# The loop of a transformer kernel's first stage is cut at another place on TensorE: ahead of a quad's second V projection instead of behind it

## The chip, the cores and the metric

The kernel runs on one core of a Trainium2 chip. The metric is the time of one execution in device microseconds (us). The kernel before was timed in three executions; one further execution was recorded by the hardware profiler, and every row below comes from that one.

## What is computed

Cut to what matters here, the reference does this for a batch of 128 sequences of 64 rows by 1024 columns:

```
y   = expert_mix(cond)[b] @ x[b] + agg_bias[b]        # 64x64 mixing matrix per batch entry
qkv = y @ w_qkv.T + b_qkv                              # 1024 -> 3 * 512
out = softmax(causal(k @ q.T)) @ v @ w_o.T + b_o       # 8 heads of 64
x   = x + out
x   = x + scale * (conv9(x) + context) @ (2 * kernel - 1)
```

All products are made in float32 quality from a high and a low part of each operand, three products for one (high with high, high with low, low with high).

## The kernel before

Two batch entries make a pair (128 rows), two pairs a quad, so there are 32 quads. The first stage carries each quad from x to the attention values; the second stage makes the output projection, the convolution and the last product. Every engine has its own program, written out in order by hand, and the programs meet only through semaphores. Nothing reorders the work.

In the first stage each engine runs `step(r, c)` once for each quad q = 2r + c. On TensorE (`pe`) a step makes, for quad q:

- four Q and K parts, `qk_part(q, 0..3, slot)`, of 48 products of 256 columns each (line L1317), from `y_hi` and `y_lo`;
- two V parts, `v_part(q, 0, slot)` and `v_part(q, 1, slot)`, of 24 products of 512 columns each (L1327), one for each pair of the quad;
- the scores of both pairs, `score` (L1344), 16 small float32 products of 64 by 64 a pair, which the engine runs as 32 matmuls, and ahead of each pair a `nop` (L1338) that carries the waits;
- between them, mixing of x for quad q + 1 (`mix_x`, L1296) and attention values of quad q - 1 (`values`, L1359).

`slot` is the half of `y_hi` and `y_lo` that the quad uses; it is the quad's parity. `at(r, c, d)` gives the quad, the loop index and the slot of the step d further on. A product of the large parts is two instructions, a weight load (the rows of the engine PEld) and the matmul (PE).

`run_steps` runs quads 0 and 1 as straight code, quads 2 to 29 in a hardware loop of two steps a turn (`Fori`, L91), which makes 14 turns and takes its backward branch 13 times, and quad 30 as straight code. Quad 31 is the closing step, written out behind it. The body of the loop is code that is the same in every turn; its branch is at its end. In the second stage a loop of 27 turns (L336) runs one quad a turn.

In the kernel before the order at a turn's end on TensorE is: scores of both pairs of quad q, `v_part(q, 1)`, the loop's branch, `qk_part(q + 1, 0)`.

Of the kernel before, what the change touches and what calls it, by code (L numbers as in the profile page):

```python
# [18 lines left out]
QUADS = PAIRS // 2  # L19
# [55 lines left out]
def live(t, steps=PAIRS):  # L75
    return not isinstance(t, int) or 0 <= t < steps


def at(r, c, d):
    r2, c2 = r + (c + d) // 2, (c + d) % 2  # L80
    return 2 * r2 + c2, r2, c2


def pair(q, e):
    return 2 * q + e, q, e


def run_steps(eng, step, first, loop_from, loop_to, last):
    for s in range(first, loop_from):
        step(s // 2, s % 2)  # L90
    with eng.Fori(loop_from // 2, loop_to // 2) as r:  # L91
        step(r, 0)
        step(r, 1)
    for s in range(loop_to, last + 1):
        step(s // 2, s % 2)
# [65 lines left out]
def build(nc, x, cond, fside, w0, b0, w1, b1, w2, b2, experts, bias_k,  # L161
# [203 lines left out]
    with whole, nc.Block() as block:  # L365
# [867 lines left out]
        def _(pe):  # L1233
# [49 lines left out]
            def mix_x(t, r, c):  # L1283
                if isinstance(t, int) and t == 0:
                    for b in range(2):
                        pe.wait_ge(mix_out[b], MIXES // 2)
                pe.wait_ge(x_in[c], 16 * (r + 1))
                pe.wait_ge(mix_in[c], 32 * (r + 1))
                if live(t - 1):
                    pe.wait_ge(y_added, 2 * t)  # L1290
                pe.nop(nofuse=True)
                for h in range(HC):
                    for half in range(2):
                        for b in range(2):
                            cols = slice(h * P + SEQ * half, h * P + SEQ * half + SEQ)
                            last = pe.matmul(y_ps[b][SEQ * half:SEQ * half + SEQ, h * SEQ:(h + 1) * SEQ], x_sb[rows_of(b), c, cols],  # L1296
                                             mix_sb[rows_of(b), c, :], start=True, stop=True)
                            if h == HC - 1 and half == 1:
                                last.then_inc(y_acc, 1)

            def bank_ready(q, i):
                if isinstance(q, int) and q == 0:
                    pe.wait_ge(wt_lo, min(4 * (i + 1), 2 * FT) if i < 4 else 2 * FT)
                    pe.wait_ge(chain_dve, 16)
                if not isinstance(q, int) or 6 * q + i >= 2:
                    pe.wait_ge(qkv_out, 6 * q + i - 1)

            def qk_part(q, i, slot):
                if i == 0:
                    pe.wait_ge(y_low, 4 * (q + 1))  # L1310
                bank_ready(q, i)
                for half in range(2):
                    cols = slice((2 * i + half) * P, (2 * i + half + 1) * P)
                    n = 0
                    for h in range(HC):
                        for w, y in ((wqk_hi, y_hi), (wqk_hi, y_lo), (wqk_lo, y_hi)):
                            last = pe.matmul(qkv_ps[i % 2][:, half * 2 * P:(half + 1) * 2 * P], w[:, h, cols], y[:, slot, h, :],  # L1317
                                             start=(n == 0), stop=(n == 3 * HC - 1))
                            n += 1
                last.then_inc(qkv_acc, 1)  # L1320

            def v_part(q, e, slot):
                bank_ready(q, 4 + e)
                n = 0
                for h in range(HC):
                    for y, w in ((y_hi, wv_hi), (y_hi, wv_lo), (y_lo, wv_hi)):
                        last = pe.matmul(qkv_ps[e][:, :], y[:, slot, h, e * P:(e + 1) * P], w[:, h, :],  # L1327
                                         start=(n == 0), stop=(n == 3 * HC - 1))
                        n += 1
                last.then_inc(qkv_acc, 1)  # L1330
# [33 lines left out]
            def product(bank, left, right, fresh):  # L1364
                n = 0
                for a in range(2):
                    for v, w in ((vals_hi, wo_hi), (vals_hi, wo_lo), (vals_lo, wo_hi)):
                        last = pe.matmul(bank[:, :], v[:, left, a, :], w[:, right, a, :], start=(fresh and n == 0),  # L1368
                                         stop=(n == 5), skip_group_check=True)
                        n += 1  # L1370
                last.then_inc(out_acc, 1)

            def out_first(q):

                if isinstance(q, int) and q == 0:
                    pe.wait_ge(wo_low, WO_POOL.index(B11) + 1)
                    pe.wait_ge(bands_low, 2)
                pe.wait_ge(vals_low, 4 * q + 1)
                if live(q - 1):
                    pe.wait_ge(x1_added, 7 * q)  # L1380
                product(chain_ps, A11, B11, True)
                if isinstance(q, int) and q == 0:
                    pe.wait_ge(wo_low, WO_POOL.index(B21) + 1)
                product(plain_ps, A12, B21, True)
                if isinstance(q, int) and q == 0:
                    pe.wait_ge(wo_low, WO_POOL.index(T1) + 1)
                    pe.wait_ge(qkv_out, 6 * QUADS - 1)
                pe.wait_ge(vals_low, 4 * q + 2)
                product(pair_ps, S1, T1, True)
                if isinstance(q, int) and q == 0:  # L1390
                    pe.wait_ge(wo_low, WO_POOL.index(T2) + 1)
                pe.wait_ge(x1_added, 7 * q + 1)
                product(chain_ps, S2, T2, False)
# [19 lines left out]
            def turn_wo(*phases):  # L1413
                for n in phases:
                    pe.wait_ge(wo_in[n % 2], 16 * (n // 2 + 1))
                    if n == 0:
                        pe.wait_ge(wt_lo, 2 * FT)
                    if n >= 2:
                        pe.wait_ge(wo_copied, n - 1)
                    for a in range(HP):  # L1420
                        last = pe.transpose(vo_ps[n % 2][:, a * P:(a + 1) * P], wo_rows[n % 2][:, a * P:(a + 1) * P], ident[:, :])
                    last.then_inc(wo_turned, 1)

            def turn_bands():
                pe.wait_ge(padded, 1)
                pe.wait_ge(y_added, 2 * PAIRS)
                for d in range(2):
                    for q in range(PH):
                        first = 7 + PH * d - q
                        last = pe.transpose(band_ps[d][:, q * SEQ:(q + 1) * SEQ],  # L1430
                                            conv_pad[:, first:first + PH, :].rearrange("o k i -> o (k i)"), ident[0:SEQ, 0:SEQ])
                    last.then_inc(bands_turned, 1)

            def step(r, c, closing=False):
                q, _, slot = at(r, c, 0)
                early = isinstance(q, int) and q == 0
                if live(q, QUADS):
                    qk_part(q, 0, slot)
                    qk_part(q, 1, slot)
                if live(q + 1, QUADS):  # L1440
                    mix_x(*pair(q + 1, 0))
                if closing:
                    turn_bands()
                if live(q, QUADS):
                    qk_part(q, 2, slot)
                if early:
                    turn_wo(0, 1)
                if live(q, QUADS):
                    qk_part(q, 3, slot)
                if early:  # L1450
                    turn_wo(2, 3)
                if live(q - 1, QUADS):
                    values(*pair(q - 1, 0))
                if live(q + 1, QUADS):
                    mix_x(*pair(q + 1, 1))
                if live(q, QUADS):
                    v_part(q, 0, slot)
                if early:
                    turn_wo(4, 5)
                if live(q - 1, QUADS):  # L1460
                    values(*pair(q - 1, 1))
                if live(q, QUADS):
                    score(*pair(q, 0))
                    score(*pair(q, 1))
                    v_part(q, 1, slot)
                if early:
                    turn_wo(6, 7)

            def convolve(t, r, c):
                if isinstance(t, int) and t == 0:  # L1470
# [31 lines left out]
            def quad(q):  # L1502
# [10 lines left out]
                feed(*at(q, 0, 1))  # L1513

            run_setup(gate, turn_tile, step)
            run_steps(pe, step, 0, LOOP, ENDS, LAST - 1)
            step((QUADS - 1) // 2, 1, True)
            out_first(0)
            out_second(0)
            out_third(0)  # L1520
# [40 lines left out]
```

## Time and profile before

| | us |
|---|---|
| median of three executions | 2296.28 |
| their lowest and highest | 2294.94, 2298.42 |
| the profiled execution | 2290.2 |
| its span, from the first to the last instruction of the program | 2288.0 |
| TensorE busy in the span | 2236.7 (98%) |
| VectorE, GpSimd, ScalarE busy | 1355.6, 974.0, 403.4 |

A matmul's end in the profile is modelled, so that rows of products overlap: the time from one start to the next is what a product takes of the engine. "Idle" in a row counts from the end of the row before. Rows of an engine whose name ends in q (PEldq) are those of its sequencer, which decodes the instructions ahead of the engine: branches, waits and register work.

### The profile page before, as it was taken

The page shows a single profiled execution, that of the slowest core. Times are in us where ns is not written, and L with a number is a line of the kernel's source. Part 1 is how long each engine was busy: PE and PEld are TensorE (multiplying, and loading weights), DVE is VectorE, ACT ScalarE, POOL GpSimd, SP SyncE. Part 2 cuts the span into 40 slices and gives each one's busy share as a digit, 9 for nine tenths or more (in the row PEclk, how much of TensorE's full clock was granted, in tenths as well). Part 3 has the DMA queues.
Part 4 walks back from the last instruction along what each step waited for, and adds up shares of the span by engine and source line. Part 5 has one row for each costly group of instructions (what it writes and reads, how often), then busy time and mean ns, then how long its engine had stood idle before and what let it go on. Part 6 is the DMA issues. An engine that isn't in the chain of part 4 may idle for free.

```text
span 2288.0 us, 53586 instructions
## 1 busy us (share of the span) xinstructions
PE 2236.7 (98%) x20966; PEld 1999.7 (87%) x20966; DVE 1355.6 (59%) x2072; ACT 403.4 (18%) x699; POOL 974.0 (43%) x606
## 2 busy tenths in 40 slices
PE   6999999999999999999999979999999999999999
PEld 5999999999999898989999868888888888888887
DVE  4456565666656565657565675555555655555554
ACT  3111111111111111111111222222222222222211
POOL 1543434343434343434434444444444444444432
PEclk9999999999999999999999999999999999999999
DMA  6321212121212222221211257777777777777773
GB/s 205 135 84 62 90 60 88 56 87 65 86 67 80 72 76 76 71 81 66 86 61 70 86 161 203 199 206 206 189 202 196 192 197 196 200 190 195 204 198 123
DMA packets 183769, 295.37 MB, mean 129 GB/s; under 512 B 30692, under 2 KB 113636, under 8 KB 183524
## 3 DMA queue, kind: packets, MB, share of 16 engines
q1 hardware_dynamic: 183596, 292.62, 43.8%
q8 instruction: 162, 2.65, 0.5%
q14 instruction: 11, 0.09, 0.0%
HBM read 172.74 MB, written 119.80 MB: 128 GB/s over the span
## 4 chain that ended last, share of the span: by engine, by line
PE 93%; DMA 2%; DVE 2%; POOL 1%; issue 1%; SPq 1%; ACT 0%; DVEq 0%; POOLq 0%
PE qkv_ps L1317 30%; PE qkv_ps L1327 15%; PE qkv_ps L1497 10%; PE vo_ps L1497 10%; PE y_ps L1368 9%; PE score_ps L1479 8%; PE qkv_ps L1368 3%; PE y_ps L1296 3%; PE vo_ps L1359 2%; PE score_ps L1344 1%; POOL xb L630 1%; DMA x<-xb_d 0%; DVE probs_t L1043 0%; DVE vals_lo L1064 0%; DVE x L1078 0%
## 5 line engine op out<-in xcount | busy, mean ns | idle before, releaser
L1317 PE MATMUL qkv_ps<-y_lo,wqk_hi 128*128 128x256 f32 x2048 | 575.4, 281 | 7.9 <-issue 7.9
L1317 PE MATMUL qkv_ps<-y_hi,wqk_hi 128*128 128x256 f32 x2048 | 579.1, 283 | 1.3 <-POOL y_lo L621 1.2
L1317 PE MATMUL qkv_ps<-y_hi,wqk_lo 128*128 128x256 f32 x2048 | 575.2, 281 | 0.0
L1317 PEld LDWEIGHTS qkv_ps<-y_hi,wqk_lo 128*128 128x128 f32 x2048 | 385.9, 188 | 9.1 <-issue 9.1
L1317 PEld LDWEIGHTS qkv_ps<-y_hi,wqk_hi 128*128 128x128 f32 x2048 | 385.8, 188 | 6.1 <-POOL y_lo L621 1.5
L1317 PEld LDWEIGHTS qkv_ps<-y_lo,wqk_hi 128*128 128x128 f32 x2048 | 385.8, 188 | 1.1
L706 POOL TENSOR_TENSOR conv_lo<-conv,conv_hi 128x512 fp32r<-128x512 f32 x128 | 176.2, 1399 | 394.0 <-ACT conv_hi L862 394.0
L621 POOL TENSOR_TENSOR y_lo<-y_sum,y_hi 128x512 fp32r<-128x512 f32 x128 | 176.1, 1398 | 283.2 <-ACT y_hi L790 283.2
L613 POOL TENSOR_TENSOR scores<-scores,masked 128x512 f32<-128x512 f32 x64 | 82.6, 1291 | 470.4 <-DVE scores L1007 470.4
L630 POOL TENSOR_TENSOR xb<-x_sb,bo_sb 128x1024 f32<-128x1024 f32 x64 | 253.0, 3952 | 6.8 <-DMA xb_d<-xb 6.8
L1043 DVE STREAM_TRANSPOSE probs_t<-scores 32x256 f32<-32x256 f32 x512 | 223.3, 436 | 9.6
L698 POOL TENSOR_TENSOR win_lo<-win,win_hi 128x1032 fp32r<-128x1032 f32 x64 | 161.2, 2518 | 122.8 <-ACT win_hi L853 122.8
L1327 PE MATMUL qkv_ps<-wv_hi,y_hi 128*128 128x512 f32 x512 | 206.6, 404 | 0.0
L1497 PE MATMUL qkv_ps<-signs,conv_hi 128*128 128x512 f32 x512 | 200.7, 392 | 5.6 <-POOL conv_lo L706 5.6
L1497 PE MATMUL qkv_ps<-signs,conv_lo 128*128 128x512 f32 x512 | 200.3, 391 | 0.0
L1327 PE MATMUL qkv_ps<-wv_hi,y_lo 128*128 128x512 f32 x512 | 200.1, 391 | 0.0
L1327 PE MATMUL qkv_ps<-wv_lo,y_hi 128*128 128x512 f32 x512 | 199.7, 390 | 0.0
L1497 PE MATMUL vo_ps<-signs,conv_hi 128*128 128x512 f32 x512 | 199.2, 389 | 0.0
L1497 PE MATMUL vo_ps<-signs,conv_lo 128*128 128x512 f32 x512 | 199.2, 389 | 0.0
L1000 DVE TENSOR_TENSOR v_sb<-qkv_ps,v_bias 128x512 f32<-128x512 f32 x64 | 44.3, 692 | 199.5 <-PE qkv_ps L1327 199.5
L991 DVE TENSOR_TENSOR qk_t<-qkv_ps,qk_bias 128x512 f32<-128x512 f32 x128 | 88.1, 688 | 120.4 <-PE qkv_ps L1317 118.9
L862 ACT ACTIVATE conv_hi<-conv 128x512 fp32r<-128x512 f32 x128 | 78.6, 633 | 416.2 <-DVE conv L1151 416.2
(160 smaller groups left out, 4043.2 us busy)
## 6 DMA issues: line engine op xcount, KB each, us to landing
x_sb<-in_x_dram SPq DMA_DIRECT2D x64, 512.0 KB, 4.3
xb_d<-xb SPq DMA_DIRECT2D x64, 512.0 KB, 3.2
x<-xb_d SPq DMA_DIRECT2D x64, 512.0 KB, 4.4
x_d<-x SPq DMA_DIRECT2D x64, 512.0 KB, 3.6
win<-x_d SPq DMA_DIRECT2D x512, 64.0 KB, 4.0
x_res<-x_d SPq DMA_DIRECT2D x64, 512.0 KB, 4.3
out_dram<-result SPq DMA_DIRECT2D x64, 512.0 KB, 2.9
vals_d<-vals SPq DMA_DIRECT2D x64, 256.0 KB, 2.0
```

The costliest lines, as they stand in the source:

```text
L613: nc.gpsimd.tensor_tensor(scores[:, :, :], scores[:, :, :], masked[:, :].unsqueeze(1).to_broadcast([P, HEADS, SEQ]), ALU.add).then_inc(sco ...
L621: nc.gpsimd.tensor_tensor(y_lo[:, slot, :, cols], y_sum[:, :, rows_of(b)], y_hi[:, slot, :, cols].bitcast(F32), ALU.subtract).then_inc(y_l ...
L630: nc.gpsimd.tensor_tensor(xb[:, :, :], x_sb[:, c, :].rearrange("p (j q) -> p q j", q=PH), bo[:, :].rearrange("p (j q) -> p q j", q=PH), AL ...
L698: nc.gpsimd.tensor_tensor(win_lo[:, c].rearrange("p b g j -> p (b g) j"), win[:, c], win_hi[:, c].rearrange("p b g j -> p (b g) j").bitcas ...
L706: nc.gpsimd.tensor_tensor(conv_lo[:, c, :, part], conv[:, :, part], conv_hi[:, c, :, part].bitcast(F32), ALU.subtract).then_inc(conv_low, 1)
L991: nc.vector.tensor_tensor(qk_t[:, 2 * i:2 * i + 2, :], qkv_ps[i % 2][:, :].rearrange("p (a n) -> p a n", a=2), qk_bias[:, 2 * i:2 * i + 2] ...
L1043: last = nc.vector.transpose(probs_t[there:there + TURN, c, :, TURN * i:TURN * (i + 1)], scores[here:here + TURN, :, TURN * j:TURN * (j + 1)])
L1317: last = pe.matmul(qkv_ps[i % 2][:, half * 2 * P:(half + 1) * 2 * P], w[:, h, cols], y[:, slot, h, :], start=(n == 0), stop=(n == 3 * HC - 1))
L1327: last = pe.matmul(qkv_ps[e][:, :], y[:, slot, h, e * P:(e + 1) * P], w[:, h, :], start=(n == 0), stop=(n == 3 * HC - 1))
L1368: last = pe.matmul(bank[:, :], v[:, left, a, :], w[:, right, a, :], start=(fresh and n == 0), stop=(n == 5), skip_group_check=True)
L1479: last = pe.matmul(conv_ps[g // 2][:, (g % 2) * 2 * NJ:(g % 2 + 1) * 2 * NJ], band[:, d, g, :], w[:, c, :, g, d:d + NJ], start=(n == 0), s ...
L1497: last = pe.matmul(ffn_ps[b][:, :], m[:, c, p].rearrange("p g o -> p (g o)"), signs[:, p, b * BANK:(b + 1) * BANK], start=(n == 0), stop=( ...
```

## The change

TensorE's step now begins with the second V part of the quad before, `v_part(q - 1, 1)`, and no longer ends with `v_part(q, 1)`. The four phases of turning weights that stood behind the first quad's V part (`turn_wo(6, 7)`) move with it, and the last quad's second V part is written out behind the closing step. Counted in quads, TensorE makes the same products in the same order; what differs is where the code of one turn of the loop begins and ends. No other engine's program changes.

```
 def step(r, c, closing=False):
     q, _, slot = at(r, c, 0)
     early = isinstance(q, int) and q == 0
+
+    if live(q - 1, QUADS):
+        v_part(q - 1, 1, at(r, c, 1)[2])
+    if isinstance(q, int) and q == 1:
+        turn_wo(6, 7)
     if live(q, QUADS):
         qk_part(q, 0, slot)
         qk_part(q, 1, slot)
...
     if live(q, QUADS):
         score(*pair(q, 0))
         score(*pair(q, 1))
-        v_part(q, 1, slot)
-    if early:
-        turn_wo(6, 7)
...
 step((QUADS - 1) // 2, 1, True)
+v_part(QUADS - 1, 1, 1)
 out_first(0)
```

On TensorE, where the loop of the first stage ends, the kernel before has the last products of the V part right ahead of the loop's counter and branch (a row is one instruction or a run of equal ones, with its line, its tiles and size and the semaphores that it waits for):

```order
L1327 MATMUL qkv_ps<-wv_hi,y_hi 128x512
L1327 MATMUL qkv_ps<-wv_lo,y_hi 128x512
L1327 MATMUL qkv_ps<-wv_hi,y_lo 128x512
L91 REGISTER_ALU
L91 COMPARE_AND_BRANCH
L1317 MATMUL qkv_ps<-y_hi,wqk_hi 128x256 [waits qkv_out,y_low]
```

In the changed kernel the scores of the quad stand at that place:

```order
L1344 MATMUL score_ps<-qk_t 64x64 [waits qkv_out,scores_cut]
L1344 MATMUL score_ps<-qk_t 64x64 x15
L91 REGISTER_ALU
L91 COMPARE_AND_BRANCH
L1327 MATMUL qkv_ps<-wv_hi,y_hi 128x512 [waits qkv_out]
```

The 24 products of 512 columns that stood between the scores and the branch have gone from there. The row behind the branch is in both the first of the step of quad 30, which runs once the loop has ended.

On TensorE, where the loop begins, the kernel before has the loop's entry, two register instructions and the first Q and K part:

```order
L91 UNCONDITIONAL_BRANCH
L91 ISA
L1306 ISA [waits y_low]
L1317 MATMUL qkv_ps<-y_hi,wqk_hi 128x256 [waits qkv_out]
L1317 MATMUL qkv_ps<-y_lo,wqk_hi 128x256
L1317 MATMUL qkv_ps<-y_hi,wqk_lo 128x256
```

In the changed kernel the V part of the quad before stands there:

```order
L91 UNCONDITIONAL_BRANCH
L91 ISA
L1327 MATMUL qkv_ps<-wv_hi,y_hi 128x512 [waits qkv_out]
L1327 MATMUL qkv_ps<-wv_lo,y_hi 128x512
L1327 MATMUL qkv_ps<-wv_hi,y_lo 128x512
```

The 24 products are now the first that follow the branch, and the Q and K part follows them.

## Rows read from the trace of the kernel before

**Rows 1.** The page: span, busy time by engine, the two costliest lines of the chain.

```profile
span 2288.0 us, 53586 instructions
PE 2236.7 (98%) x20966; PEld 1999.7 (87%) x20966; DVE 1355.6 (59%) x2072; ACT 403.4 (18%) x699; POOL 974.0 (43%) x606
PE 93%; DMA 2%; DVE 2%; POOL 1%; issue 1%; SPq 1%; ACT 0%; DVEq 0%; POOLq 0%
```

**Rows 2.** TensorE's waits over the span: us in total, times, longest.

```profile
PE y_ps L1368 <- DVE x L1078: 11.8, 6, 4.1
PE qkv_ps L1317 <- issue: 7.9, 13, 1.0
...
PE qkv_ps L1368 <- DVE x L1078: 2.9, 2, 2.0
```

**Rows 3.** TensorE in time at one turn's end: start, us, product.

```profile
904.80 1.11 PE L1344 MATMUL score_ps<-qk_t 64*64 64x64 f32 x64
905.85 0.50 PE L1327 MATMUL qkv_ps<-wv_hi,y_hi 128*128 128x512 f32 x1
...
907.34 0.39 PE L1327 MATMUL qkv_ps<-wv_hi,y_hi 128*128 128x512 f32 x1
907.57 0.39 PE L1327 MATMUL qkv_ps<-wv_lo,y_hi 128*128 128x512 f32 x1
...
911.20 0.39 PE L1327 MATMUL qkv_ps<-wv_hi,y_lo 128*128 128x512 f32 x1
911.42 0.35 PE L1317 MATMUL qkv_ps<-y_hi,wqk_hi 128*128 128x256 f32 x1
911.61 0.28 PE L1317 MATMUL qkv_ps<-y_lo,wqk_hi 128*128 128x256 f32 x1
...
913.26 0.28 PE L1317 MATMUL qkv_ps<-y_hi,wqk_hi 128*128 128x256 f32 x1
914.57 0.28 PE L1317 MATMUL qkv_ps<-y_lo,wqk_hi 128*128 128x256 f32 x1 [1.04 <-issue]
```

**Rows 4.** Branches of the first loop, all turns: ns min/median/max, first and last start.

```profile
L91 PEldq COMPARE_BRANCH  x14: 83/3466/3912, 207.1 to 1219.0; - x14
```

**Rows 5.** Branches of the second stage's loop, all turns.

```profile
L336 PEldq COMPARE_BRANCH  x27: 76/208/225, 1434.2 to 2210.9; - x27
```

**Rows 6.** The sequencer at the turn's end of rows 3.

```profile
L1338 PEldq EVENT_SEMAPHORE  x2: 51/51/51, 904.6 to 905.0; - x2
L91 PEldq ALU_OP  x1: 32/32/32, 907.4 to 907.4; - x1
L91 PEldq COMPARE_BRANCH  x1: 3657/3657/3657, 907.5 to 907.5; - x1
```

**Rows 7.** Transfers from 907.4 to 916: GB/s in 40 slices, the instruction queue.

```profile
GB/s 19 0 0 0 76 0 0 0 0 0 0 0 0 0 0 0 0 0 0 0 76 0 0 0 0 0 0 0 0 0 0 0 0 0 0 0 0 0 76 0
q8 instruction: 3, 0.05, 2.8%
```

**Rows 8.** Stretches of one turn of either loop: us, PE busy (products), clock, DMA.

```profile
829.70:907.40 77.70, 77.22 (x994) 1.00 0.21 75
1434.20:1464.00 29.80, 29.80 (x156) 1.00 0.74 197
```

**Rows 9.** Instruction packets from 129 to 1220; the second loop's whole transfers.

```profile
q8 instruction: 138, 2.26, 0.8%
...
q1 hardware_dynamic: 104432, 153.02, 73.9%
```

**Rows 10.** The first branch, its sequencer and TensorE behind it.

```profile
L91 PEldq COMPARE_BRANCH  x1: 3912/3912/3912, 207.1 to 207.1; - x1
...
210.84 0.39 PE L1327 MATMUL qkv_ps<-wv_hi,y_lo 128*128 128x512 f32 x1
211.29 0.38 PE L1317 MATMUL qkv_ps<-y_hi,wqk_hi 128*128 128x256 f32 x1
```

**Rows 11.** Stretches around two idle times between the stages.

```profile
1303.30:1307.10 3.80, 0.00 (x0) 0.95 0.68 128
1307.20:1310.00 2.80, 2.80 (x7) 0.50 0.56 181
1310.10:1312.90 2.80, 2.80 (x12) 1.00 0.00 0
1322.80:1324.80 2.00, 0.00 (x1) 1.00 1.22 198
1324.80:1327.80 3.00, 3.00 (x12) 1.00 0.89 149
1340.90:1344.20 3.30, 3.30 (x40) 0.50 0.05 16
```

More of the change, by code:

```diff
@@ L1436, in step @@
                 early = isinstance(q, int) and q == 0
+                if live(q - 1, QUADS):
+                    v_part(q - 1, 1, at(r, c, 1)[2])
+                if isinstance(q, int) and q == 1:
+                    turn_wo(6, 7)
                 if live(q, QUADS):
@@ L1464, in step @@
                     score(*pair(q, 1))
-                    v_part(q, 1, slot)
-                if early:
-                    turn_wo(6, 7)
             def convolve(t, r, c):
@@ L1517, in _ @@
             step((QUADS - 1) // 2, 1, True)
+            v_part(QUADS - 1, 1, 1)
             out_first(0)
```

## The prediction

> **What bounds the kernel now.** I read the page first: TensorE is busy for 98% of the span and holds 93% of the chain that ended last, so whatever keeps it from starting a product in the first stage lengthens the kernel [rows 1]. Then TensorE's waits. Most are at the seam between the stages; only one repeats inside the first stage: 13 times, 7.9 us in all, ahead of a Q and K product, released by "issue", which means that no semaphore was awaited [rows 2]. Thirteen is the number of backward branches of that loop. The timeline of one turn's end shows the place: the V part runs to 911.20, the Q and K part starts at 911.42 on time, 16 of its products start 0.118 us apart, and the 17th comes 1.31 us behind the 16th instead [rows 3]. Read in the same way, all 13 turns have the gap ahead of the 17th product, of 0.5 to 1.31 us from start to start. So it is no data that is late, it is code.
>
> The sequencer's rows say why. The backward branch of this loop lasts 3.34 to 3.91 us each time, with a median of 3.47 over 14 rows of which the one of 0.08 us is the last turn's, which isn't taken [rows 4]; the second stage's loop has the same kind of branch at 0.21 us [rows 5]. A turn of the first loop is 992 matmuls, with their weight loads near 2000 instructions, one of the second 154 [rows 8] (the stretches take in two matmuls of a neighbour). The queue that carries instructions moved 138 packets of 16 KB while the first loop ran, and has no row at all while the second ran [rows 9]. Around the branch of rows 3 it moved three: near 908.3, 911.7 and 915.6 [rows 7] (a slice is 0.215 us). The branch, decoded at 907.5, ended at 911.1; the gap ended at 914.57. I read this as two loads of code, one behind the other: the first holds the loop's beginning up to the 17th product and is what the branch lasts for, the second brings what follows.
>
> The first load costs nothing today. When the branch was decoded at 907.5, seven of the 24 V products had started and 17 were still ahead of it in TensorE's queue [rows 3, 6]. At 0.227 us each (907.34 to 907.57) that is 3.9 us of work, as long as the longest branch. The second load is hidden behind 16 products of 0.118 us, which are too short for it: that is the gap.
>
> **The change, part by part.** The products, their operands and their waits stay as they are, and so does every other engine's program. Three things move.
>
> First, the gap. Behind the branch there are now 24 V products ahead of the Q and K part. The loop begins 48 instructions earlier, and if code is loaded in blocks with fixed borders, the border that stood ahead of the 17th Q and K product stays there: 24 times 0.227 and 16 times 0.118, 7.3 us, lie ahead of it. If it moves with the loop, it is 16 V products, 3.6 us. The second load took from 911.1 to 914.57, 3.4 us, in the longest case. Either way it fits. What is won is the gap from start to start: 7.9 us of idle, and for each of 13 the 0.281 less 0.118 us by which the modelled end of the 16th product hides it, 2.1 us: **10.0 us**. The bounds are 8 us (the idle alone) and 10.0.
>
> Second, the branch. It now stands behind the scores, and these are short: 64 matmuls from 904.80 to about 905.7, 0.014 us each [rows 3]. The sequencer decoded the waits of the first pair's scores at 904.6 and of the second's at 905.0 [rows 6]; another 0.4 us for the second pair's matmuls and 0.1 for the counter put the branch at 905.5. TensorE was ready for the first V product at 905.85 [rows 3]. So the cover is 0.35 us where it was 3.9. The branch takes its 3.47 us, as its target is loaded anew in each of the 13 turns and the loop is no shorter. Behind a branch that outlasted the queue, the first product started 0.28 us later (207.1 and 3.91 make 211.01; the product at 211.29 [rows 10]), with one register instruction more than now; I take 0.2. That leaves 3.47 + 0.2 - 0.35 = 3.32 us a turn, 13 times: **43.2 us**. No wait of another engine can absorb it: what else the step waits for is there already, since nothing but "issue" is in TensorE's waits in this stretch [rows 2]. The ends: 3.34 + 0.2 - 0.5 = 3.04 (a cover of all the scores' half) and 3.91 + 0.28 - 0.3 = 3.89 a turn, 39.5 to 50.6 us.
>
> The rows show 17 products in the queue at the branch, which is what the cover is worked out from. The Trainium skill gives TensorE a queue of 64 (Advanced Engine Details and Errata, Engine Queue Depths), by which 32 products could stand ahead of the branch; as an estimate 32 score matmuls would be 0.45 us of cover, and the sum would be some 1.5 us lower. The trace does not show so deep a queue here.
>
> Third, the clock. TensorE will stand still for 3.3 us in each turn. Behind an idle time of 3.90 us its granted clock was at half, 1.2 of 2.4 GHz, for the products from 1307.2 to 1310.0; behind one of 2.0 us it stayed at full [rows 2, 11]. An idle time of 3.3 us isn't in the rows. It lies two thirds of the way from the one to the other, so I let 9 of 13 turns fall. In 2.80 us at the lower clock 7 products of 512 columns were counted, in the next 2.80 us at the full one 12: the 5 that are missing are 1.2 us. The longest such stretch that I read is 3.3 us, and if all of it were V products it would cost half of itself, 1.7 [rows 11]. I take 1.4 us a fall. 9 times 1.4 is **12.6 us**; the bounds are 0 and 13 times 1.7, 22 us.
>
> The loop's entry and exit are now behind scores too, but the entry goes to the next instruction and the exit branch lasts 0.08 us [rows 4]: under 0.3 us together.
>
> Sum: -10.0 + 43.2 + 12.6 = +45.8 us. The profiled execution took 2290.2 us for a span of 2288.0 and would take 2336; it lies 6 us under the median of the timed runs, 2296.28, so on that scale I predict **2342 us**.
>
> **The rivals.**
>
> - *Stall without the clock.* The idle time is too short for a fall: +33.2 us, 2329. For it: 2.0 us did nothing, and 3.3 is below every idle time that did. Against it: it is nearer to 3.9.
> - *Only the gap goes (faster).* The V products cover the second load, and the branch costs nothing, for instance because its load is started early enough: -10.0 us, 2286. It decides if the branch leaves under 10.0 / 13 = 0.77 us a turn uncovered, that is, if it were decoded 2.5 us sooner than I say. For it: in the kernel before not one branch delays its first product by more than about a quarter of a us. Against it: the 17 products that hid it are the very ones that move.
> - *The target is already there (faster).* Then the branch lasts 0.2 us as in the second loop [rows 5], nothing but the gap changes, and the time is 2286 to 2288. Against it: 13 of 13 loads. The Trainium skill gives TensorE room for 2048 instructions (Runtime: NRT & Kernel Launch, Instruction fetch mechanics), and a turn of this loop is just below that; it also says that a taken branch with its target outside the loaded window waits for a load. If that room served the whole turn there would be no gap today, and the trace shows one each time.
> - *The loads queue up.* Code is also loaded ahead past the loop's end shortly before the branch. If the branch, 1.9 us sooner now, had to wait for that load, 1.9 more a turn would make 25 us more: 2367. Nothing in the rows shows two loads in each other's way.
> - *Loss and gain cancel*: the uncovered part is near 0.77 us a turn. Nothing points there but chance.
>
> **How the numbers follow.** The forecast (stall, and the clock falls in most turns) 0.64, stall without the clock 0.18, only the gap 0.07, target there 0.03, queued loads 0.05, cancelled 0.03. About 0.2% (4.6 us) is what a measurement of this kernel tells from no change. Faster is 0.07 + 0.03 = 0.10, the same 0.03, slower 0.87. The range reaches from the stall's lower bound without the clock (-10.0 + 39.5 = +29.5, 2326; I write 2325) to its upper bound with every turn falling (-10.0 + 50.6 + 22 = +62.6, 2359); it leaves out 0.18.
>
> **What would show it.** Right: "issue" gone ahead of L1317, and in its place 13 waits ahead of L1327 of some 3.3 us by "issue", about 43 us in all; the branch at L91 with its 3.3 to 3.9 us as before; a clock of 0.5 behind most of these waits; a turn of about 81 us instead of 77.9. Wrong: a branch under 1 us, or one decoded more than 2 us ahead of the last score. The prediction fails most easily if code for a branch's target can be fetched before the branch is decoded.

## The result and the profile after

| | before | after |
|---|---|---|
| median of five executions, us | 2296.28 | 2356.6 |
| lowest and highest | 2294.94, 2298.42 | 2352.49, 2359.78 |
| ratio, 95% interval | | 1.0264 (1.0251 to 1.0276) |
| span of the profiled execution | 2288.0 | 2357.6 |

The change made the kernel 60.3 us slower; 2342 was predicted, with a range of 2325 to 2359. In the profiled executions the spans differ by 69.6 us: the one after is the slowest of its five, at 2359.78 us, and the one before, at 2290.2, is faster than all that were timed.

TensorE's waits of the changed kernel come first (us in total, times, longest), with its page's lines on busy time, to be set beside [rows 1, 2]:

```profile
span 2357.6 us, 53600 instructions
PE 2264.0 (96%) x20966; PEld 2020.2 (86%) x20966; DVE 1356.3 (58%) x2072; ACT 403.7 (17%) x699; POOL 972.2 (41%) x606
...
PE qkv_ps L1327 <- issue: 50.8, 13, 4.2
PE y_ps L1368 <- DVE x L1078: 11.8, 6, 4.1
```

The 13 stops ahead of the Q and K part (7.9 us) are gone, and 13 stops ahead of the V part have come (50.8 us), again released by "issue", by nothing that another engine did. TensorE is busy 27 us longer with the same 20966 matmuls; that this is a lower clock is shown below. The largest of the other waits, 11.8 us, is unchanged.

The loop's branch on TensorE's sequencer, to be set beside [rows 4] (ns min/median/max, first and last start):

```profile
L91 PEldq COMPARE_BRANCH  x14: 83/4038/4322, 207.0 to 1286.6; - x14
```

It is somewhat longer than before, 4.04 us in the median instead of 3.47. Now one turn's end in time, beside [rows 3], and the same turn in stretches (us, PE busy, granted clock, DMA share, GB/s):

```profile
703.43 1.11 PE L1344 MATMUL score_ps<-qk_t 64*64 64x64 f32 x64
708.57 0.79 PE L1327 MATMUL qkv_ps<-wv_hi,y_hi 128*128 128x512 f32 x1 [4.03 <-issue]
709.16 0.63 PE L1327 MATMUL qkv_ps<-wv_lo,y_hi 128*128 128x512 f32 x1
709.59 0.63 PE L1327 MATMUL qkv_ps<-wv_hi,y_lo 128*128 128x512 f32 x1
...
714.65 0.39 PE L1327 MATMUL qkv_ps<-wv_hi,y_lo 128*128 128x512 f32 x1
714.88 0.40 PE L1327 MATMUL qkv_ps<-wv_hi,y_hi 128*128 128x512 f32 x1
...
716.71 0.40 PE L1327 MATMUL qkv_ps<-wv_hi,y_lo 128*128 128x512 f32 x1
716.95 0.28 PE L1317 MATMUL qkv_ps<-y_hi,wqk_hi 128*128 128x256 f32 x1
```

```profile
704.60:708.50 3.90, 0.00 (x0) 0.90 0.21 71
708.60:711.10 2.50, 2.50 (x6) 0.50 0.03 7
711.20:714.50 3.30, 3.30 (x9) 0.50 0.00 0
714.60:716.90 2.30, 2.30 (x11) 1.00 0.04 7
```

The scores end, TensorE stands still for 4.03 us, and then the V products start 0.43 us apart at half clock until 714.6 and 0.23 us apart at full clock behind it. A stop of this kind is paid for twice.

The 13 V parts from the first of their products to the first Q and K product: us, PE busy, weight loads busy, granted clock, DMA share, GB/s (first, second, fourth and the sum of all 13):

```profile
211.09:219.08 7.99, 7.99 (x24) 6.18 (x24) 0.68 0.02 4
294.31:301.50 7.19, 7.19 (x24) 5.57 (x24) 0.76 0.02 5
...
459.21:467.70 8.49, 8.49 (x24) 6.52 (x24) 0.64 0.01 4
...
sum 98.51, PE 98.48 PEld 76.29; mean PE 7.58 PEld 5.87
```

Before, such a part took 5.57 us (905.85 to 911.42 in [rows 3]). In none of the 13 turns is the clock at full throughout: eight parts take 6.9 to 7.2 us and lose 1.4 to 1.6 us each, five take 8.0 to 8.5 and lose 2.4 to 2.9. The lower clock costs 98.51 less 13 times 5.57, **26.1 us**.

So the sum of the profile is: gap -10.0; stops 50.8 and 13 times the 0.07 us by which the modelled end of the last score hides a start, 51.7; clock 26.1. Together that is +67.8 of the 69.6. A turn takes 83.0 us (13 turns from the first branch at 207.0 to the last at 1286.6), where about 81 was forecast.

### The profile page after: what moved, and what is told of

It reads as the page before. It is cut to its first block, busy times and chain, and to the rows that moved or that the text cites. A ratio compares the mean times of both kernels' runs of the same rounds, so it can differ in the third digit from the quotient of the medians.

```text
span 2357.6 us, 53600 instructions
## 1 busy us (share of the span) xinstructions
PE 2264.0 (96%) x20966; PEld 2020.2 (86%) x20966; DVE 1356.3 (58%) x2072; ACT 403.7 (17%) x699; POOL 972.2 (41%) x606
## 4 chain that ended last, share of the span: by engine, by line
PE 91%; issue 3%; DMA 2%; DVE 2%; POOL 1%; SPq 1%; ACT 0%; DVEq 0%; POOLq 0%
PE qkv_ps L1317 29%; PE qkv_ps L1327 16%; PE qkv_ps L1499 10%; PE vo_ps L1499 10%; PE y_ps L1368 8%; PE score_ps L1481 7%; PE qkv_ps L1368 3%; PE y_ps L1296 3%; PE vo_ps L1359 2%; PE score_ps L1344 1%; POOL xb L630 1%; DMA x<-xb_d 0%; DVE probs_t L1043 0%; DMA rows_z<-in_L_attn_w_qkv_dram 0%; DVE vals_lo L1064 0%
## 5 line engine op out<-in xcount | busy, mean ns | idle before, releaser
L1317 PE MATMUL qkv_ps<-y_hi,wqk_hi 128*128 128x256 f32 x2048 | 579.0, 283 | 0.4 <-POOL y_lo L621 0.4
L1317 PE MATMUL qkv_ps<-y_lo,wqk_hi 128*128 128x256 f32 x2048 | 575.7, 281 | 0.0
L1317 PE MATMUL qkv_ps<-y_hi,wqk_lo 128*128 128x256 f32 x2048 | 575.4, 281 | 0.0
L1317 PEld LDWEIGHTS qkv_ps<-y_hi,wqk_hi 128*128 128x128 f32 x2048 | 386.1, 189 | 4.2 <-POOL y_lo L621 0.8
L1317 PEld LDWEIGHTS qkv_ps<-y_lo,wqk_hi 128*128 128x128 f32 x2048 | 385.9, 188 | 1.4
L1317 PEld LDWEIGHTS qkv_ps<-y_hi,wqk_lo 128*128 128x128 f32 x2048 | 386.1, 189 | 0.0
L1327 PE MATMUL qkv_ps<-wv_hi,y_hi 128*128 128x512 f32 x512 | 218.3, 426 | 50.8 <-issue 50.8
L1327 PE MATMUL qkv_ps<-wv_lo,y_hi 128*128 128x512 f32 x512 | 210.1, 410 | 0.0
L1327 PE MATMUL qkv_ps<-wv_hi,y_lo 128*128 128x512 f32 x512 | 209.1, 408 | 0.0
L1327 PEld LDWEIGHTS qkv_ps<-wv_hi,y_hi 128*128 128x128 f32 x512 | 102.4, 200 | 76.7 <-issue 52.5
L782 ACT ACTIVATE scores<-scores 128x512 f32<-128x512 f32 x64 | 40.5, 632 | 660.9 <-DVE scores L1017 660.9
```

## The experiments

The theory: a taken branch of this loop lasts until the code at its target is loaded, which costs nothing while enough work is queued on TensorE ahead of it; a second load follows, and the gap of the kernel before is the first border between two loads. The main rival: the V part is a bad first piece of work for a turn in itself, for what it awaits or reads, and the branch is innocent. Ratios are to the kernel before in the same runs, which took 2293.32 us beside the first four kernels and 2295.68 beside the last two.

**No branch at all.** Straight code in place of the loop, on TensorE alone:

```
-run_steps(pe, step, 0, LOOP, ENDS, LAST - 1)
+for s in range(0, LAST):
+    step(s // 2, s % 2)
```

> TensorE's first stage as straight code, no loop and no branch; products, order and waits as in both kernels. Theory (both the gap of before and the stall of the change come from loading code behind a taken branch): no 'issue' wait ahead of L1317 or L1327, no fall of the clock in the first stage; 10 us under the kernel before, 2286 us, ratio 0.9956 (0.995 to 0.997). Rival (the V part as the first work of a turn awaits its bank or its data): the stall has nothing to do with a branch, and the time is that of the kernel before within 0.1%, with its 13 gaps.

Measured: 2281.68 us, ratio 0.9953 (0.994 to 0.9967). The stretch of the first stage has no idle time of TensorE left and a full clock; the second row is the instruction queue in it (packets, MB, share):

```profile
134.00:1200.00 1066.00, 1066.00 (x13753) 1.00 0.21 75
...
q8 instruction: 108, 1.77, 0.7%
```

The products come in the order that both kernels have, so their order and what they wait for cost nothing: the rival falls. Straight code has to be loaded too (108 packets on the instruction queue in this stretch), and none of that stops TensorE; what costs is the load behind a taken branch. The run also gives the worth of the gap: 11.6 us where 10.0 was worked out, with an interval of 7.6 to 13.8.

**A cut inside the V part, 16 ahead of the branch and 8 behind it.** `v_part` gets a first and a last product, and the change becomes:

```
+    v_part(q - 1, 1, at(r, c, 1)[2], 16, 3 * HC)    # at the step's begin
...
+    v_part(q, 1, slot, 0, 16)                       # at the step's end
```

> The loop is cut inside the V part: 16 of its 24 products ahead of the branch, 8 behind it. Theory (a branch is free if the products queued ahead of it last as long as its code load, and what follows it lasts as long as the second load): 16 times 0.227 = 3.6 us of cover against a branch of 3.5 to 4.0, so 0 to 0.5 us a turn uncovered; 8 times 0.227 and 16 times 0.118 = 3.7 us behind it, so no gap: 4 to 10 us under before, ratio 0.9955 to 0.998, no fall of the clock. Rival (any V product behind the branch is what costs): slower than before by a third of the change's loss, 8 of 24, +20 us, ratio 1.009.

Measured: 2288.84 us, ratio 0.998 (0.997 to 0.999): 4.5 us under before, at the lower end of what was expected. TensorE's wait and the branch:

```profile
PE qkv_ps L1329 <- issue: 4.2, 8, 0.7
...
L91 PEldq COMPARE_BRANCH  x14: 83/3956/4377, 207.0 to 1215.6; - x14
```

The gap is gone, and 8 of the 13 branches outlast the 16 products by up to 0.7 us, as they are of the longer sort here too (3.96 us in the median). What decides is how much V stands ahead of the branch, not whether V stands behind it.

**The kernel before, its loop 48 instructions further on.** In `mix_x`, ahead of the waits of the very first pair:

```
+for n in range(48):
+    pe.wait_ge(consts, 1)
+    pe.nop(nofuse=True)
```

> The kernel before, with 48 instructions that wait for nothing put on TensorE far ahead of the loop, so that the loop's code stands 48 instructions further on. Theory (code is loaded in blocks of 256 instructions with fixed borders, and the gap is the first border behind the branch, 17 products on): the border moves to some 240 instructions behind the branch, the second load is hidden, all 13 gaps go, 10 us less, ratio 0.9956 (0.995 to 0.997); the 48 cost 0 to 2 us once. Rival (what the first load brings is counted from the branch's target, 16 products whatever its place): the gaps stay, ratio 1.000 to 1.001.

Measured: 2281.62 us, ratio 0.9948 (0.9934 to 0.9961), with straight code the best of all kernels here. The branch, the first stage and, from one turn, the products around the 17th behind a branch (the V part ends, the Q and K part begins at 905.15):

```profile
L91 PEldq COMPARE_BRANCH  x14: 76/3482/3752, 207.2 to 1209.6; - x14
...
134.00:1200.00 1066.00, 1066.00 (x13707) 1.00 0.22 75
...
904.92 0.39 PE L1330 MATMUL qkv_ps<-wv_hi,y_lo 128*128 128x512 f32 x1
905.15 0.28 PE L1320 MATMUL qkv_ps<-y_hi,wqk_hi 128*128 128x256 f32 x1
...
906.92 0.28 PE L1320 MATMUL qkv_ps<-y_hi,wqk_hi 128*128 128x256 f32 x1
907.04 0.28 PE L1320 MATMUL qkv_ps<-y_lo,wqk_hi 128*128 128x256 f32 x1
```

Nothing in the loop has changed but its address, the branches last 3.48 us as before, and all 13 gaps are gone; the 17th product follows the 16th by 0.12 us. So the gap is a border that does not move along with the loop. The Trainium skill says the same of how code arrives (Runtime: NRT & Kernel Launch, Instruction fetch mechanics): in blocks of 16 KiB, 256 instructions. The rows agree on the size, with 138 packets of 16 KB in the first loop [rows 9], and 48 instructions were enough to move the 17th product away from the border; where the next border lies they don't show.

**The changed kernel, its loop 96 instructions further on.** The same lines with 96, in the changed kernel.

> The changed kernel with 96 such instructions far ahead of the loop. The branch of the changed kernel lasted 3.8 to 4.3 us, 0.55 more than before, and the instruction packet that is loaded ahead past the loop's end moved 0.1 to 0.7 us ahead of it instead of 2.2. Theory (that packet is in the way of the target's): with the loop's end 96 instructions further on in its block, the packet moves earlier, the branch is back at 3.4 to 3.6, and 13 times 0.5 = 7 us are won on the changed kernel: ratio to before 1.023. Rival (the branch lasts longer for another reason): 1.026 to 1.027. In either the stall of over 3 us and the falls of the clock stay.

Measured: 2355.56 us, ratio 1.0274 (1.026 to 1.0288): no gain in the time. The branch, TensorE's waits, the 96 waits on its sequencer, and the last of the 13 V parts with the sum of all:

```profile
L91 PEldq COMPARE_BRANCH  x14: 76/3462/4072, 213.9 to 1279.4; - x14
...
PE qkv_ps L1330 <- issue: 44.2, 13, 3.9
...
PE y_ps L1299 <- issue: 9.8, 1, 9.8
...
L1287 PEldq EVENT_SEMAPHORE  x96: 51/51/51, 37.8 to 48.3; - x96
...
1201.08:1208.18 7.10, 7.10 (x24) 5.55 (x24) 0.77 0.01 2
sum 91.28, PE 91.26 PEld 71.31; mean PE 7.02 PEld 5.49
```

What was said of the branch came true, 3.46 us in the median instead of 4.04, and the stops are 44.2 us instead of 50.8. What was said of the time did not: the 96 waits take 10.5 us and make a stop of 9.8 us ahead of L1299, where the changed kernel awaits a transfer for 4.5; the first branch comes at 213.9 instead of 207.0. These 6.9 us eat the 6.6 that the stops give back. From the first branch to the last the loop takes 1065.5 us instead of 1079.6, and the rest of that is clock: the 13 V parts take 91.28 us instead of 98.51, the longest 7.10. This execution is the fastest of its five, and the one profiled of the changed kernel the slowest of its five; in the medians, 2355.56 and 2356.6 us, the difference does not show, and whether the shorter stops or the execution made it stays open.

That the packet loaded ahead is what lengthens the branch fits the rows: in the microsecond ahead of one branch of the changed kernel the instruction queue moved one packet, and none ahead of one here. It was not tried in another way.

```profile
q8 instruction: 1, 0.02, 5.8%
```

**8 ahead, 16 behind.** As the cut above, with 8 in place of 16.

> The loop is cut so that 8 of the 24 V products stand ahead of the branch and 16 behind it. Theory: cover of 0.35 + 8 times 0.227 = 2.2 us against a branch of 3.5 to 4.0 and 0.2 to restart leaves TensorE idle for 1.5 to 2.0 us a turn, 13 times, 20 to 26 us by 'issue'; no gap behind it. An idle time of 2.3 us between the stages leaves the clock at full in the changed kernel, so no falls here: 10 to 16 us over before, ratio 1.004 to 1.007. Rival (the clock falls behind any such stop, and falls cost what they cost in the changed kernel, some 2 us each): 36 to 42 us over, ratio 1.016 to 1.018.

Measured: 2312.68 us, ratio 1.0082 (1.0055 to 1.0109): 17 us over before, one over what the theory had, and far from the rival's 36. TensorE's wait, then the stretch behind one stop of 1.86 us and the two in and behind one of 2.18, and last two whole V parts, each with a stop of 2.18 us in it, without and with a fall of the clock:

```profile
PE qkv_ps L1329 <- issue: 24.1, 13, 2.2
...
1001.39:1004.00 2.61, 2.61 (x8) 0.62 0.03 6
...
287.30:289.40 2.10, 0.00 (x0) 1.00 0.03 8
289.47:292.00 2.53, 2.53 (x11) 1.00 0.03 6
...
285.18:293.23 8.05, 5.87 (x24) 4.35 (x24) 1.00 0.10 37
...
1078.20:1087.83 9.63, 7.45 (x24) 5.48 (x24) 0.82 0.10 32
```

With stops of 1.6 to 2.2 us the clock fell in two turns of 13, where stops of 3.6 to 4.2 us in the changed kernel, and of 3.2 to 3.9 with the 96 waits, let it fall in all. The theory had no falls. This sets the stop and the clock apart: a stop alone costs little more than it lasts (8.05 us is 5.57 and 2.18 and 0.3), and a fall 1.6 us on top. The stops, 24.1 us, are inside the 20 to 26 that were expected, with the longer sort of branch again (3.85 us in the median); with 10.0 less for the gap and 3.2 for two falls that makes 17.

**Six branches instead of 13.** The changed kernel with four steps in a turn:

```
+with pe.Fori(1, 1 + (ENDS - LOOP) // 4) as f:
+    for s in range(4):
+        step(2 * f - 1 + s // 2, s % 2)
```

> The changed kernel with four steps in a turn of TensorE's first loop instead of two: 7 turns, 6 taken branches instead of 13; products, order and waits as before. Theory (the loss is per taken branch: 2353.8 at 13 against 2281.7 without any is 5.5 us each): 2281.7 + 6 times 5.0 to 5.6 = 2312 to 2315 us, ratio 1.008 to 1.010, and 6 idle times of over 3 us, each with a fall of the clock. Rival (the loss comes from the place of the V part in the step, which is the same here in every step): the ratio of the change, 1.026.

Measured: 2320.13 us, ratio 1.0112 (1.0095 to 1.0129). TensorE's wait and its branch:

```profile
PE qkv_ps L1327 <- issue: 24.7, 6, 4.6
...
L1520 PEldq COMPARE_BRANCH  x7: 83/4043/4627, 283.8 to 1245.0; - x7
```

Six stops, 4.1 us each, and all six with a fall of the clock. The time was expected at 2312 to 2315. Against straight code (0.9953 of 2295.68, 2284.9) it is 35 us, 5.9 a branch, where 5.0 to 5.6 was expected: the direction is the theory's, the size is a little over, with one stop of 4.6 us among the six. The ends of the two intervals allow 4.9 to 7.2 a branch, so this miss is within the noise. The rival's 1.026 lies far outside the interval: the loss goes with the number of taken branches.

## Why the prediction was right, and where its sizes were off

- *The gap of 10.0 us is code, not data, and goes.* So it was: in the changed kernel nothing stops ahead of L1317 by "issue". Its worth is 10.0 us in the profile, 11.6 and 11.7 by the two kernels without it.
- *The branch loses its cover.* So it was, at the place and for the reason given. The term was 43.2 us, the profile has 51.7, a little over its upper bound of 50.6. Two numbers in it were off: the branch was taken at the 3.47 us of before and lasts 4.04, 7 us in 13 turns; the rest, 0.1 us a turn, is the cover, 0.26 us (4.04 and 0.2 to restart, less a stop of 3.98) instead of 0.35. The 0.45 us of cover by 32 queued score matmuls, priced beside it, are not in the rows.
- *The clock.* The mis-sized term. I let 9 of 13 stops lower it at 1.4 us each, 12.6 us. It fell in all 13, 2.0 us each, 26.1, over the upper bound of 22. Eight falls cost 1.4 to 1.6 us, about what I took, and those of the fourth experiment 1.45 each (91.28 less 13 times 5.57); five cost 2.4 to 2.9, and that a fall can cost so much I did not have. The share of 9 was a guess from the length of the stop. The stop was 3.9 us and not 3.3, as long as the one that I had seen lower the clock in the kernel before; but stops of 3.2 us lowered it too, and the fifth experiment has a stop of 1.86 us that lowered it and one of 2.18 that didn't, so the length alone was no ground for a share. What decides whether the clock falls, and why five falls cost more, stays open.
- *The rivals.* That only the gap would go is refuted by the stops. That loads would queue up, which had been given 25 us, holds in small if the packet loaded ahead is the cause: the fourth experiment shows 0.6 us a branch. That the target is already there did not happen in any of the 13 branches.

Both errors were on one side, and so the time, 2356.6, came out near the upper end of the range. That it came out inside is in part luck. The sum of the terms, which was +45.8, would have been +67.8 with the sizes measured, over the upper bound of +62.6. The medians lie only 60.3 us apart, as the profiled execution after is 3.2 us over its median and the one before 6.1 under its own.

The aim that can be read into the change, long products behind the branch to bridge the second load, does work: the gap vanished. But the same products had been bridging the first load.

## What to carry to other kernels

Look at the sequencer's rows of a loop's branch. Here one lasted 3.5 us where another took 0.2, and its target's code was being loaded: look at the instruction queue beside it. The work that is queued ahead of such a branch has to last as long as the load. Put long products ahead of the branch, and see where the first border of the code behind it falls: moving the loop on by 48 instructions that do no work won here what cutting the loop elsewhere was meant to win (11.7 us), and straight code won the same. Reckon with the clock as well as the stop: the stops of some 4 us cost 51.7 us here, and half as much again, 26.1, in clock.

## What the runs showed of the hardware that was not expected

- In the three kernels where no code packet moved in the 1.7 us ahead of them (before, and the two with waits put in) the taken branches of the first loop last 3.30 to 4.07 us, with medians of 3.46 to 3.48. Where one moved at most 1.1 us ahead (the change, both cuts, four steps a turn) they last 3.38 to 4.63, with medians of 3.85 to 4.04. The branch of the second stage, with no packet on the instruction queue, takes 0.21 us [rows 5, 9].
- The length of a stop alone does not tell whether the clock falls: one of 1.86 us was followed by a clock of 0.62 over the next 2.6 us, one of 2.18 us by a full one.
- A wait on TensorE that is long fulfilled is not free: 96 of them in a row came 0.11 us apart, and the first branch came 6.9 us later. The 48 of the third experiment took 5.3 us and put nothing off (first branch at 207.2 instead of 207.1), as TensorE awaited a transfer for 5.1 us there anyway.
